# A fused gated cross-attention and low-rank FFN kernel: row sums placed among the value subtractions, the last batch put in the loop's order, low-rank products over stacked rows

## What was changed

VectorE's row sum of the even steps runs after the third value chunk instead of before the first, and the chain that follows it comes two chunks later. In the last batch the last two heads' values are computed where the loop computes them, through four banks; the output blocks 0 and 1 and the first two blocks of wo are split earlier, block 0's lo part on GpSimd, and the first projection goes by row tiles, each pair waiting for a third of the last subtraction. In the FFN the second low-rank matmuls contract one operand with the parts stacked at rows 0, 32 and 64 in place of three matmuls, and the first low-rank matmuls have 128 columns of stationary operand.

```diff
+THIRDS = (0, 32, 64)
+LAST3 = THIRDS[2]
...
-        b1h, b1l = k_hi[0:4, 0:HID], k_lo[0:4, 0:HID]
-        b3h, b3l = v_hi[0:4, HID:2 * HID], v_lo[0:4, HID:2 * HID]
-        a2h, a2l = (t[:, 2 * HID:2 * HID + 2 * len(HCH)] for t in (v_hi, v_lo))
+        b1_rows, b3_rows = k_hi[0:LAST3 + 4, 0:HID], v_hi[0:LAST3 + 4, HID:2 * HID]
+        b2_rows = wv_hi[0:LAST3 + 2, 3 * TOK:3 * TOK + F]
+        t13_rows = pt[0:LAST3 + 4, 10 * TOK:11 * TOK]
+        t2_rows = wk_hi[0:LAST3 + 2, 3 * F:3 * F + TOK]
+        a13_cols = NF * 4 + 128
+        a13_both = k_lo[:, 0:2 * a13_cols]
+        a13_hi, a13_lo = (k_lo[:, i * a13_cols:(i + 1) * a13_cols] for i in range(2))
+        a2h, a2l = (t[:, 2 * HID:2 * HID + 2 * len(HCH) + 128] for t in (v_hi, v_lo))
         w2h = wk_hi[:, 0:3 * F].rearrange("p (j n) -> p j n", j=3)
         w2l = wk_lo[:, 0:3 * F].rearrange("p (j n) -> p j n", j=3)
-        t2h, t2l = wk_hi[0:2, 3 * F:3 * F + TOK], wk_lo[0:2, 3 * F:3 * F + TOK]
         ash = wv_hi[:, 0:3 * TOK].rearrange("p (j t) -> p j t", j=3)
         asl = wv_lo[:, 0:3 * TOK].rearrange("p (j t) -> p j t", j=3)
-        b2h, b2l = wv_hi[0:2, 3 * TOK:3 * TOK + F], wv_lo[0:2, 3 * TOK:3 * TOK + F]
-        t13h, t13l = pt[0:4, 10 * TOK:11 * TOK], pt[0:4, 11 * TOK:12 * TOK]
...
-                    sp.wait_ge(ot_ready, k - 1)
+                    if k == 2:
+                        sp.wait_ge(ot0_ready, 1)
+                    else:
+                        sp.wait_ge(ot_ready, k - 2)
...
-            load_next(L_FFN + 2, HID, b13[:, 0, :], 4)
-            load_next(L_FFN + 3, HID, b13[:, 1, :], 4)
+            load_next(L_FFN + 2, HID, b13[:, 0, :], LAST3 + 4)
+            load_next(L_FFN + 3, HID, b13[:, 1, :], LAST3 + 4)
             load_next(L_FFN + 4, 2 * len(HCH), a2)
-            load_next(L_FFN + 5, F, b2, 2)
+            load_next(L_FFN + 5, F, b2, LAST3 + 2)
...
+            def lo_rows(n, width, both, rows):
+
+                pool.wait_ge(split_hi, n + 1)
+                own = both[0:rows, :]
+                nc.gpsimd.tensor_tensor(own, staging(SLOT[n], rows, width), own.bitcast(F32),
                                         ALU.subtract).then_inc(split_done, 1)
...
                     if p == 3 and then == LAST:
-                        lo_part(L_WO, SLOT[L_WO], W4, wo_hi[0], wo_lo[0])
-                    if p == 3 and then == LAST:
                         add_w(s - 1)
                     probs_lo(s)
                     if p == 2 and then == NEXT_BATCH:
                         for q in range(PARTS):
                             ctx_lo(L_SWITCH + 1 + q, SLOT[L_SWITCH + 1 + q], q)
                         lo_part(L_SWITCH + 1 + PARTS, SLOT[L_SWITCH + 1 + PARTS], W4, wv_hi[:, :], wv_lo[:, :])
-                    if p != 2 or then != LAST:
+                    if p == 2 and then == LAST:
+                        pool.wait_ge(ot_hi_ready, 1)
+                        nc.gpsimd.tensor_tensor(ot_lo[0], qo[:, head_cols(0)], ot_hi[0].bitcast(F32),
+                                                ALU.subtract).then_inc(ot0_ready, 1)
+                        for k in range(2):
+                            lo_part(L_WO + k, SLOT[L_WO + k], W4, wo_hi[k], wo_lo[k])
+                    else:
                         add_w(s)
 
             split_q(0, 0, 0)
             each_step(pool, body)
-            for k in range(1, NG4):
+            nc.gpsimd.memset(a13_both.bitcast(F32), 0.0).then_inc(rows_zeroed, 1)
+            nc.gpsimd.memset(t13_rows.bitcast(F32), 0.0).then_inc(rows_zeroed, 1)
+            nc.gpsimd.memset(a2h.bitcast(F32), 0.0).then_inc(rows_zeroed, 1)
+            nc.gpsimd.memset(a2l.bitcast(F32), 0.0).then_inc(rows_zeroed, 1)
+            for k in range(2, NG4):
                 lo_part(L_WO + k, SLOT[L_WO + k], W4, wo_hi[k % 2], wo_lo[k % 2])
             lo_part(L_FFN, SLOT[L_FFN], HID, w1h, w1l)
             lo_part(L_FFN + 1, SLOT[L_FFN + 1], HID, w3h, w3l)
-            lo_part(L_FFN + 2, SLOT[L_FFN + 2], HID, b1h, b1l, 4)
-            lo_part(L_FFN + 3, SLOT[L_FFN + 3], HID, b3h, b3l, 4)
-            lo_part(L_FFN + 4, SLOT[L_FFN + 4], 2 * len(HCH), a2h, a2l)
-            lo_part(L_FFN + 5, SLOT[L_FFN + 5], F, b2h, b2l, 2)
+            lo_rows(L_FFN + 2, HID, b1_rows, 4)
+            lo_rows(L_FFN + 3, HID, b3_rows, 4)
+            lo_part(L_FFN + 4, SLOT[L_FFN + 4], 2 * len(HCH), a2h[:, 0:2 * len(HCH)], a2l[:, 0:2 * len(HCH)])
+            pool.wait_ge(blk_used, NG4 - 1)
+            nc.gpsimd.memset(t2_rows.bitcast(F32), 0.0).then_inc(rows_zeroed, 1)
+            lo_rows(L_FFN + 5, F, b2_rows, 2)
...
-                    if p == 2 and then == LAST:
-                        break
                     if p == 2 and then == NEXT_GROUP:
...
-                        if p == 0 or c % CPP != CPP - 1:
+                        if p == 2 and then == LAST:
+                            if c == 3:
+                                split_out(0)
+                            elif c in (8, 11):
+                                hi_part(L_WO + c // 11, W4, wo_hi[c // 11])
+                        if p == 0 or c % CPP != CPP - 1 or then == LAST:
                             continue
...
+                    if p == 2 and then == LAST:
+                        break
                     take_w(s)
                 if then != LAST:
                     return
-                s, v = it * PAIRS + 3, it * 2 + 1
-                act.wait_ge(w_done, s - 1)
-                split_out(0)
-                for c in range(NCH):
-                    v_hi_use(v, c, V_LATE)
-                    if c in (6, 7):
-                        exp_use(s, c - 6)
-                    elif c == 8:
-                        hi_part(L_WO, W4, wo_hi[0])
-                    elif c == 9:
-                        exp_use(s, 2)
+                s = it * PAIRS + 3
+                act.wait_ge(w_done, s)
+                split_out(1)
                 take_w(s - 1)
                 for j in range(KUSES):
+                    exp_use(s, j)
                     probs_hi(s, j)
                 take_w(s, LAST_BANK)
-                hi_part(L_WO + 1, W4, wo_hi[1])
...
+            act.wait_ge(rows_zeroed, 4)
+            nc.scalar.activation(a13_hi[:, 0:NF * 4].rearrange("p (f r) -> p f r", f=NF), a13_raw[:, :, :],
+                                 copy).then_inc(a_hi, 1)
+
+            for k in range(2, NG4):
+                act.wait_ge(blk_used, k - 1)
+                hi_part(L_WO + k, W4, wo_hi[k % 2])
...
-            nc.scalar.activation(t13h, banks[0:4, T13_BANK, 0:TOK], copy, scale=LORA).then_inc(t13_hi, 1)
+            nc.scalar.activation(t13_rows[0:4, :], banks[0:4, T13_BANK, 0:TOK], copy, scale=LORA).then_inc(t13_hi, 1)
+            act.wait_ge(t13_hi, 1)
+            nc.scalar.activation(t13_rows[THIRDS[1]:THIRDS[1] + 4, :], t13_rows[0:4, :].bitcast(F32),
+                                 copy).then_inc(t13_hi, 1)
...
-                row_sum(s, 0)
...
-            def values(v):
-
-                between = {3: sums_turn, 4: sums_quads, 5: sums_gather, 6: sums_rows, 7: sums_invert, 8: sums_spread}
+            def values(v, s):
+
+                between = {5: sums_turn, 6: sums_quads, 7: sums_gather, 8: sums_rows, 9: sums_invert, 10: sums_spread}
                 for c in range(NCH):
                     v_lo_use(v, c)
-                    if c in between:
+                    if c == 2:
+                        row_sum(s, 0)
+                    elif c in between:
                         between[c](v)
 
             def body(it, g, b, then):
                     if p % 2 == 0:
                         max_use(s + 1)
                         spread_max(s + 1)
+                        if p == 2 and then == LAST:
+                            break
                         out_use(s, b, p, it * 2 + p // 2)
                         continue
                     softmax_short(s)
                     max_use(s + 1)
                     spread_max(s + 1)
                     softmax_long(s + 1)
-                    if then == LAST:
-                        break
-                    values(it * 2 + (p + 1) // 2)
+                    values(it * 2 + (p + 1) // 2, s + 1)
                     out_use(s, b, p, it * 2 + (p + 1) // 2)
                 if then != LAST:
                     return
-                s, v = it * PAIRS + 3, it * 2 + 1
-                for step in (sums_turn, sums_quads, sums_gather, sums_rows, sums_invert, sums_spread):
-                    step(v)
-                max_use(s)
-                out_use(s - 2, b, 1, v)
-                for c in range(NCH):
-                    v_lo_use(v, c, V_LATE)
-                    if c == 2:
-                        spread_max(s)
-                    elif c in (5, 6, 7):
-                        dve.wait_ge(p_lo_done, (s - 1) * KUSES + (c - 4))
-                        subtract(s, c - 5)
-                split_out(0)
-                out_use(s - 1, b, 2, v)
+                s, n = it * PAIRS + 3, it * 2 + 2
```

(155 more changed lines are left out.)

## What the kernel has to compute

```python
# x (8, 56, 512), ctx (8, 1500, 512); 32 query heads, 8 key heads, D = 128
h = layernorm(x)
q = h @ wq / sqrt(128);  k = ctx @ wk;  v = ctx @ wv      # k, v shared by 4 query heads each
o = softmax(q k^T) v                                       # per batch and head
x = x + tanh(g_xattn) * (o @ wo)
h = layernorm(x)
def qlora(x, w, A, B):                                     # rank 2
    return x @ tile(w, (1, 4)).T + 0.5 * (x @ A.T @ B.T)
act = silu(qlora(h, w1q, a1, b1)) * qlora(h, w3q, a3, b3)  # 1376 wide
x = x + tanh(g_ffn) * qlora(act, w2q, a2, b2)
```

## Where the time went without the edit

| | before |
|---|---|
| time, median of 3 runs | 1906.9 us (1900.25 to 1910.77) |
| profiled execution | 1904.41 us, span 1902.4 us |
| granted TensorE clock, mean | 0.987 |
| TensorE matmul busy | 1816.3 us, 95% |
| VectorE busy | 1386.9 us, 73% |
| ScalarE busy | 858.7 us, 45% |
| GpSimd busy | 827.0 us, 43% |

### One profiled run, no edit

How to read it: one execution, slowest core, us unless ns; L and a number is a source line. 1 busy time by engine, 2 the same in 40 slices (tenths; PEclk the granted TensorE clock), 3 DMA queues, 4 the chain that set the end, 5 groups by cost and what they waited for, 6 DMA issues and landing times.

```text
span 1902.4 us, 31672 instructions
## 1 busy us (share of the span) xinstructions
PE 1816.3 (95%) x11796; PEld 1650.0 (87%) x11796; DVE 1386.9 (73%) x2405; ACT 858.7 (45%) x1310; POOL 827.0 (43%) x456
## 2 busy tenths in 40 slices
PE   7999999999999999998999999999999999986988
PEld 6889999999999999997899999999999999975755
DVE  2258788787878787877687787878787878775455
ACT  3435454454535354544454444545354545442332
POOL 3325354453525363636353443525263535224452
PEclk9999999999999999999999999999999999998989
DMA  4610101010101010112121010101010101003310
GB/s 162 221 44 23 44 22 43 5 60 0 65 0 65 0 65 0 54 50 104 52 93 44 21 44 0 65 0 65 0 65 0 65 0 66 1 1 125 120 33 20
DMA packets 21616, 90.44 MB, mean 48 GB/s; under 512 B 2938, under 2 KB 2938, under 8 KB 19012
## 3 DMA queue, kind: packets, MB, share of 16 engines
q1 hardware_dynamic: 21572, 89.83, 13.6%
HBM read 81.56 MB, written 8.26 MB: 47 GB/s over the span
## 4 chain that ended last, share of the span: by engine, by line
PE 61%; DVE 15%; issue 11%; ACT 9%; POOL 2%; DMA 1%; DVEq 0%; SPq 0%; ACTq 0%
PE banks L1033 18%; PE banks L1034 18%; PE banks L1035 18%; ACT p_sb L590 5%; PE banks L1131 5%; DVE mx L789 5%; ACT k_hi L564 2%; PE banks L1133 2%; DVE p_sb L819 2%; DVE p_sb L801 1%; DVE rs L826 1%; DVE p_sb L805 1%; POOL cx_lo L427 1%; DVE p_sb L797 1%; DVE v_lo L781 1%
## 5 line engine op out<-in xcount | busy, mean ns | idle before, releaser
L458 POOL TENSOR_TENSOR pt<-p_sb,pt 125x896 fp32r<-125x896 f32 x192 | 417.2, 2173 | 337.2 <-ACT pt L595 337.2
L1033 PE MATMUL banks<-wv_hi,cx_hi 128*125 128x256 f32 x1536 | 434.9, 283 | 37.3 <-DVE v_lo L781 37.3
L1034 PE MATMUL banks<-wv_lo,cx_hi 128*125 128x256 f32 x1536 | 431.4, 281 | 0.0
L1035 PE MATMUL banks<-wv_hi,cx_lo 128*125 128x256 f32 x1536 | 430.5, 280 | 0.0
L1033 PE MATMUL banks<-cx_hi,wk_hi 128*128 128x500 f32 (+1 forms) x832 | 327.8, 394 | 7.1 <-ACT w_sb L584 4.0
L1034 PE MATMUL banks<-cx_lo,wk_hi 128*128 128x500 f32 (+1 forms) x832 | 326.0, 392 | 0.0
L1035 PE MATMUL banks<-cx_hi,wk_lo 128*128 128x500 f32 (+1 forms) x832 | 325.7, 391 | 0.0
L1033 PEld LDWEIGHTS banks<-wv_hi,cx_hi 128*125 128x125 f32 x1536 | 285.9, 186 | 45.6 <-DVE v_lo L781 44.5
L427 POOL TENSOR_TENSOR cx_lo<-stage,cx_hi 128x1000 fp32r<-128x1000 f32 (+2 forms) x105 | 268.4, 2572 | 103.0 <-ACT cx_hi L524 94.9
L1034 PEld LDWEIGHTS banks<-wv_lo,cx_hi 128*125 128x125 f32 x1536 | 285.6, 186 | 1.3
L1035 PEld LDWEIGHTS banks<-wv_hi,cx_lo 128*125 128x125 f32 x1536 | 285.6, 186 | 0.0
(11 more groups left out here) (142 smaller groups left out, 3482.5 us busy)
## 6 DMA issues: line engine op xcount, KB each, us to landing
stage<-ctx SPq DMA_DIRECT2D x96, 500.0 KB, 4.3
stage<-wq SPq DMA_DIRECT2D x8, 1024.0 KB
stage<-wo SPq DMA_DIRECT2D x8, 1024.0 KB
q_dram<-qo SPq DMA_DIRECT2D x4, 896.0 KB, 7.6
o_dram<-qo SPq DMA_DIRECT2D x4, 896.0 KB, 3.5
qo<-q_dram SPq DMA_DIRECT2D x4, 896.0 KB, 4.6
qo<-o_dram SPq DMA_DIRECT2D x4, 896.0 KB, 5.8
stage<-wk SPq DMA_DIRECT2D x2, 1024.0 KB
```

The lines of the kernel that those rows point to most:

```text
L458: nc.gpsimd.tensor_tensor(third_of(pt_lo, j), third(j), third_of(pt_hi, j).bitcast(F32), ALU.subtract).then_inc(p_lo_done, 1)
L1033: nc.tensor.matmul(dst, ah, bh, start=first, stop=False)
L1034: nc.tensor.matmul(dst, ah, bl, start=False, stop=False)
L1035: return nc.tensor.matmul(dst, al, bh, start=False, stop=last)
```

## On the chip

The kernel now needs 1.2% more time.

| | before | after |
|---|---|---|
| time, median of 11 runs | 1909.4 us (1900.3 to 1913.8) | 1931.9 us (1917.8 to 1938.4) |
| profiled execution | 1904.41 us, span 1902.4 us | 1935.74 us, span 1934.0 us |
| granted TensorE clock, mean | 0.987 | 0.973 |

The ratio of after to before is 1.0117 (95% interval 1.0093 to 1.0142): the change made the kernel 1.2% slower. The forecast was 1856 us.

What follows compares the result with a forecast made beforehand. TensorE was taken to bound the kernel, its only recurring loop wait being for VectorE's v_lo. Gains 28.8 + 18 + 5 + 1.5 - 2 = 51 us, so 1906.9 - 51 = 1856 us, range 1846 to 1876.

Steps and rivals of the forecast that it cites:

- The row sum was to fit behind the third value subtraction: Loop over batches: the 2.95 us sum fits, as TensorE needs the fourth subtraction only some 4 us later.
- the whole 28.8 us go: Loop over batches: TensorE's 32 waits for v_lo, 28.8 us in all, vanish once the row sum is moved.
- The strongest way to a slower end: Loop: moved sum holds up the fourth subtraction, TensorE waits 2.95 us in 32 passes, 1951 us; chance of slower 0.02.
- The last batch and the FFN were to give 22.5 us: After the loop: 18 us net in the last batch, 5 and 1.5 us in the FFN, less 2 us allowed.
- 18 was forecast: Last batch: waits of 7.56 and 13.57 us go, a first projection wait of 3.1 us comes, 18 us net.
- a gain of 4.6 against 5: FFN chunks: VectorE sets the pace, spacing falls by its 0.48 us wait per chunk, about 5 us over 11 chunks.
- 1.1 us shorter against 1.5: End of the FFN: fewer second-product matmuls make the end about 1.5 us shorter.
- Where 2 us were allowed: Unpriced costs, larger loads of b1 and b3 and the new fills: a loss of 2 us allowed.
- The wait of the first projection: Last batch: first projection must wait for the last maximum, estimated 3.1 us for the chain that spreads it.
- 21.1 us counted in the forecast: Last batch: TensorE's waits of 7.56 us for late values and 13.57 us at the second output block should go.

## Review

### Why the prediction was wrong

The main cause: in the 15 steps of the loop in which GpSimd splits the next context, VectorE's gather (four copies of 32x14 within SBUF, part of the chain that follows the row sum) was moved to where GpSimd runs five subtractions back to back and soon a sixth. It stood still until they ended, in 14 of the 15 steps about 8.6 us instead of the 3.44 us that it mostly took before the change. The value subtraction behind it, and through it TensorE's scores, came late: up to the end of the loop TensorE waited 51.6 us for values where it had waited 28.8, and behind the waits its granted clock fell. With the same chain at the same places but the copies turned into reductions, the kernel took 1856.5 us, 0.9746 of before; with the copies the ratio is 1.0117.

**The row sum was to fit behind the third value subtraction, and the 28.8 us of waiting to go.** The first half held: the value matmuls wait 2.1 us in all where they waited 28.8. The failed step is the conclusion, "the whole 28.8 us go". It weighed only the sum against the fourth subtraction. The sum takes a chain along, which the change put two chunks later, and no line of the forecast asked what else runs there. The trace of the kernel before had the warning. Timeline of VectorE, and under it GpSimd, in a step of the kernel before with context to split:

```profile
1290.04 3.44 DVE L844 COPY p_sb<-p_sb 32x14 f32<-32x14 f32 x4
1293.51 0.42 DVE L781 TENSOR_TENSOR v_lo<-banks,v_hi 125x256 fp32r<-125x256 f32 x1
```

```profile
1286.04 7.05 POOL L427 TENSOR_TENSOR cx_lo<-stage,cx_hi 128x1000 fp32r<-128x1000 f32 x3
1293.49 2.35 POOL L427 TENSOR_TENSOR cx_lo<-stage,cx_hi 128x1000 fp32r<-128x1000 f32 x1 [0.40 <-ACT cx_hi L524]
```

There too four copies took 3.44 us instead of 0.68, up to the gap of 0.40 us between GpSimd's instructions. In 14 of the 15 steps TensorE did not wait behind them: its wait for values came ahead of them, at the subtraction behind the row sum. So there the delay cost nothing; in the step in which the group of heads changes, where the copies took 5.21 us, TensorE waited 1.28 us behind them. After the change GpSimd runs five subtractions without such a gap, and what hangs behind the copies is the subtraction that the scores need.

**What the loop lost.** The stretch up to VectorE's last subtraction of keys, which starts at 1681.79 us before and at 1733.44 us after, grew by 51.7 us. TensorE's waits for values in it, after the change:

```profile
PE banks L1052 <- DVE v_lo L806: 51.6, 27, 4.7
```

That is 22.8 us more than the 28.8 us before. The rest is the clock. Summed from the trace's record of the granted clock, TensorE stood at its lower level, 1.2 GHz, for 68.3 us of this stretch after and for 10.2 us before. If it got half the work done there, the 58 us more cost 29 us; that is an estimate. The two parts make 51.8 of the 51.7 us. In the kernel with reductions in place of the copies the waits for values are 2.1 us and the time at the lower level is 10.2 us again: the clock's part came and went with the wait.

**The size of the gain in the loop was right.** With the reductions the last subtraction of keys came at 1651.70 us, 30.1 us earlier than before the change, where 28.8 us had been forecast. So the step that failed is the one named, and not the price of the old wait. That this kernel's 1856.5 us meets the forecast of 1856 us is in part luck: the kernel before took 1904.85 us beside it, so its gain is 48.3 us and not 51.

**The strongest way to a slower end was named as the sum itself delaying the fourth subtraction, at 1951 us.** The direction was that of the result, the mechanism was not: that subtraction runs right behind the sum (sum from 1223.09 to 1226.03, subtraction from 1225.95, in one step after the change), and the value matmuls wait 2.1 us in all.

**The last batch and the FFN were to give 22.5 us.** With the row sum put back and everything else of the change kept, the kernel took 1886.96 us, 0.9897 of before, which is 18 us on that chip's 1904.85; in the traces the part from the last subtraction of keys to the end became 20.0 us shorter with the whole change. Its terms, from the lines of the two traces: from that subtraction to the second output block 63.9 us became 46.7, a gain of 17.2 where 18 was forecast. The 11 spacings between VectorE's starts on the FFN's 12 chunks lasted 36.7 us and now 32.1, a gain of 4.6 against 5; the part behind the last start became 1.1 us shorter against 1.5. The loads of b1 with 68 rows instead of 4 cost more than allowed: the stretch from the first residual to the first chunk of the FFN grew from 29.3 to 33.8 us. Timeline of ScalarE after, and of VectorE behind it:

```profile
1854.31 1.35 ACT L545 ACTIVATE k_hi<-stage 68x1376 fp32r<-68x1376 f32 x1 [5.88 <-DMA stage<-b]
1855.68 1.28 ACT L555 ACT_TABLE_LOAD   x1
1856.97 0.20 ACT L555 ACTIVATE std<-std 112x1 f32<-112x1 f32 x1
```

```profile
1857.21 0.16 DVE L773 RECIPROCAL rstd<-std 112x1 f32<-112x1 f32 x1 [5.03 <-ACT std L555]
```

ScalarE waits for b1 before it takes the square roots of the second layer norm, and VectorE waits 5.03 us for those. Before the change, with 4 rows, ScalarE waited 1.62 us for b1 and VectorE 0.73 us for the roots. Where 2 us were allowed, this took 4.5.

**The wait of the first projection was put at 3.1 us**, the time of the chain that spreads the last maximum. It was mis-sized: with the row sum put back and with the reductions TensorE waited 8.3 us there. Lines of VectorE and, last, GpSimd and TensorE, with the row sum put back:

```profile
1700.48 6.91 DVE L899 TENSOR_TENSOR qo<-w_sb,rinv 128x224 f32<-128x224 f32 x1
1707.31 2.01 DVE L814 TENSOR_REDUCE mx<-banks 125x224 f32<-125x1792 f32 x1
...
1697.76 9.38 POOL L431 TENSOR_TENSOR cx_lo<-stage,cx_hi 128x2048 fp32r<-128x2048 f32 x2 [4.42 <-ACT cx_hi L545]
...
1715.66 0.74 PE L1051 MATMUL banks<-cx_hi,wk_hi 128*112 128x512 f32 x1 [8.29 <-DVE p_sb L844]
```

The maximum itself starts late, behind a multiplication that takes 6.91 us where its median in this kernel is 0.38, and that ends as GpSimd ends two subtractions for wo (at 1707.14). That the two are cause and effect is read from the rows; no run tested it. In the changed kernel the same two subtractions of GpSimd hold the spreading copy for 8.60 us instead, so that the last scores wait 5.37 us and the first projection 0.94 us. That the gain of 17.2 us came out near the forecast is luck, as more went elsewhere: in the stretch to the second output block TensorE was idle for 23.5 us before, with 21.1 us counted in the forecast, and for 6.3 us after.

### What to carry to other kernels

When an instruction is moved, price what moves with it, and look at the other engines' timelines at the new place, not at the old one. A short instruction whose duration varies between steps (0.68 and 3.44 us for the same copies) is worth a look at what the other engines do meanwhile: here the delay cost next to nothing as long as TensorE did not wait behind it, and the change that put a waiter there paid. The remedy was neither order nor a wait but another instruction: the same 32x14 moved by a reduction over an axis of length 1 ran at 0.66 us beside GpSimd.

### What the runs showed of the hardware

- VectorE's copies from SBUF to SBUF waited here for GpSimd's SBUF subtractions; tensor_reduce did not. The copies took 8.61 us and the reductions 0.66 us, at the same place beside the same five subtractions. The Trainium skill, SBUF — State Buffer, section "Who interferes with whom", says that a copy can enter a two-port mode that contends with GpSimd, and that tensor_reduce never contends on this chip; these runs agree. A multiplication of two SBUF tensors took 6.91 us where its median is 0.38, and it too ended as GpSimd's subtractions ended; no run tested it further.
- The same section of the Trainium skill says that whoever issues first holds the ports for the whole instruction. Here a copy often lost more than one: begun at 1228.89 it ended at 1234.86, while GpSimd, at 2.33 us for each subtraction, ended three of them. In the last batch a copy of 128x448 took 8.60 us beside two subtractions in a row of 9.18 us together. But copies also got their turn between two subtractions in a row. In the step after the change in which the group of heads changes, the four copies took 0.96, 2.30, 2.23 and 2.24 us, each ending as one subtraction ended:

```profile
908.86 7.78 DVE L869 COPY p_sb<-p_sb 32x14 f32<-32x14 f32 x4
```

```profile
907.43 9.17 POOL L431 TENSOR_TENSOR cx_lo<-stage,cx_hi 128x1000 fp32r<-128x1000 f32 x4 [0.31 <-ACT cx_hi L545]
```

What decides whose turn it is, no run here shows.

- In the step shown TensorE idled 2.94 us between 1233.0 and 1238.0 and 0.46 us in the next 2 us; its granted clock, 1.00 until then, was 0.53 from 1240.0 to 1243.4 and 0.99 behind that. Before the change, with waits of about 0.9 us (28.8 us in 32), it stood at 1.00 in each stretch of 50 us from 1000 to 1650 us.
